# Batched opening normalisation, reordered GpSimd work and keys expanded by ScalarE in a four-layer gated cross-attention kernel

## The diff under test

The opening takes the statistics of all 32 tiles, one Newton chain for all, and then normalises five groups on VectorE and three on ScalarE, with two PSUM banks for the turned rows. In layers 1 and 3, ScalarE writes the expanded keys from PSUM in four reads, each scaled by one column of the head mask; GpSimd's expansion is gone and there are three buffers of expanded keys. In layer 3 the plus one of the softmax's sum goes from VectorE to ScalarE. GpSimd's running count comes one step later, and its scatters move to three of each four steps. TensorE runs four matmuls into the heads' bank, of which nothing is read, before it waits for the copied probabilities. In the expert blocks of layer 3 three of the first four weight gathers wait for the first block's rows, and positions are read one block ahead.

```diff
+            more = 1 if name == "ks_ready" else 0
+            return NT * sum(l < layer for l in USED_IN[name]) + more
...
-            g = group_at(u, 12)
+            g = group_at(u, 13)
             if g is not None:
                 at = CARRY[L] + 3 * g + 1
...
-                g = group_at(u, (16 if L == 1 else 13) + k)
+                g = group_at(u, (17 if L == 1 else 13) + min(k, 2))
...
             def heads(pe, t):
-                pe.wait_ge(sem["probs_t_ready"], n("probs_t_ready", t + 1))
-                pe.wait_ge(sem["vm_ready"], n("vm_ready", t + 1))
                 if t:
                     pe.wait_ge(sem["heads_ready"], n("heads_ready", t))
                 pe.sem_inc(sem["pe_passed"], 1)
+                for _ in range(4):
+                    pe.matmul(HT, const("ones"), w_attn(L, "q")[:, 0:64].unsqueeze(1).broadcast_to([P, 4, 64]), start=True,
+                              stop=True)
+                pe.wait_ge(sem["probs_t_ready"], n("probs_t_ready", t + 1))
+                pe.wait_ge(sem["vm_ready"], n("vm_ready", t + 1))
...
-                for dst, at, name, done in ((qt[t % 3], 0, "bq", "qs_ready"), (kt[t % 2], P, "bk", "ks_ready")):
...
+                for h in range(4):
+                    dst = kexp[t % 3].rearrange("p (b h t) -> p h b t", b=2, h=4)[:, h]
+                    src = XB[:, P:2 * P].rearrange("p (b t) -> p b t", b=2)
                     if L == 3:
-                        i = act.activation(dst, XB[:, at:at + P], ACT.Copy)
+                        i = act.activation(dst, src, ACT.Copy, scale=const("headmask")[:, h:h + 1])
                     else:
-                        i = act.activation(dst, XB[:, at:at + P], ACT.Identity, bias=col(f"{name}{L}"))
-                    i.then_inc(sem[done], 1)
+                        i = act.activation(dst, src, ACT.Identity, scale=const("headmask")[:, h:h + 1],
+                                           bias=key_bias[:, h:h + 1])
+                i.then_inc(sem["ks_ready"], 1)
...
+            def plus_one(act, t):
+                total = rs_sb[:, H:2 * H]
+                act.wait_ge(sem["exp_sum_ready"], n("exp_sum_ready", t + 1))
+                act.activation(total, total, ACT.Identity, bias=const("ones")[:, 0:1]).then_inc(sem["sum_plus_one"], 1)
...
                     if u < NT:
                         exponent(act, u)
+                    if L == 3 and 0 <= u - 1 < NT:
+                        plus_one(act, u - 1)
...
                 if L == 3:
-                    dve.tensor_scalar(total, total, 1.0, None, ALU.add).then_inc(sem["sum_plus_one"], 1)
                     dve.wait_ge(sem["sum_plus_one"], t + 1)
...
-                expand(pool, 0)
-                for u in range(NT + 16):
+                for u in range(NT + 18):
                     if 0 <= u - 2 < NT:
                         scale(pool, u - 2)
-                    if u + 1 < NT:
-                        expand(pool, u + 1)
...
             for b in range(4):
+                if L == 3 and b == 1:
+                    pool.wait_ge(sem["rows_loaded_0"], (n0 // 4 + 1) * 16)
                 gather_weights(b)
...
+        def start_dve(dve):
+
+            stats, moments, v, a, y, shifted = START
+            dve.wait_ge(sem["x_start_loaded"], 16)
+            for t in range(NT):
+                if t == GT:
+                    dve.wait_ge(sem["x_loaded"], 16)
+                i = dve.bn_stats(stats[:, 6 * t:6 * t + 6], x_tiles(t, 1))
+            i.then_inc(sem["ln_stats_done"], NG)
...
+            for g in START_DVE:
+                for t in range(g * GT, (g + 1) * GT):
+                    i = dve.tensor_scalar(xn_sb[:, t * D:(t + 1) * D], x_tiles(t, 1), moments[:, 2 * t:2 * t + 1],
+                                          y[:, t:t + 1], ALU.subtract, ALU.mult)
+                i.then_inc(sem["rows_normalised"], 1)
...
+            for g in range(NG):
+                if g + 1 in START_ACT:
+                    normalise(g + 1)
+                ln_act(act, g, bank(6 + g % 2), g * GT, GT)
```

More of the change, by code:

```diff
@@ L100 @@
 x_updated ln_stats_done ln_aggr_done ln_shifted ln_guessed newton_steps xn_centred xn_ready xn_turned xt_group_ready xt_tile_ready
-ctx_staged q_projected k_projected v_projected q_ready k_ready v_ready kexp_ready scores_ready
+ctx_staged q_projected k_projected v_projected q_ready k_ready v_ready scores_ready
 row_max_ready scores_centred exp_ready exp_sum_ready exp_recip_ready probs_ready probs_turned probs_t_ready
@@ L204, in flamingo @@
         qt = [cut(P) for _ in range(3)]
-        kt = [cut(P) for _ in range(2)]
-        kexp = [cut(512) for _ in range(2)]
+        key_bias = cut(4)
+        kexp = [cut(512) for _ in range(3)]
         vm_all = cut(5 * HP * 32)
@@ L645, in a0_pool @@
             steps(pool, 2, step, 2)
-        USED_IN = dict(qs_ready=(1, 3), ks_ready=(1, 2, 3), kexp_ready=(1, 3), biased_ready=(3,), bias_scaled=(3,),
+        USED_IN = dict(qs_ready=(1, 3), ks_ready=(1, 2, 3), biased_ready=(3,), bias_scaled=(3,),
                        vs_projected=(1, 3), vm_ready=(1, 3), scores_centred=(0, 1, 3), k_projected=(0, 2),
@@ L655, in past @@
         def past(layer, name):
-            return NT * sum(l < layer for l in USED_IN[name])
+            more = 1 if name == "ks_ready" else 0
+            return NT * sum(l < layer for l in USED_IN[name]) + more
         XB = bank(0)
@@ L753, in stream_dve @@
                 dve.wait_ge(sem["slots_found"], STREAM[L] + g + 1)
-            g = group_at(u, 13)
+            g = group_at(u, 14)
             if g is not None and L == 1:
@@ L765, in stream_act @@
                 act.activation(best, best, ACT.Exp, scale=-1.0).then_inc(sem["gates_ready"], 1)
-            g = group_at(u, 14)
+            g = group_at(u, 15)
             if g is not None and L == 1:
@@ L890, in scores @@
                 pe.wait_ge(sem["qs_ready"], n("qs_ready", t + 1))
-                pe.wait_ge(sem["kexp_ready"], n("kexp_ready", t + 1))
+                pe.wait_ge(sem["ks_ready"], n("ks_ready", t + 1))
                 if t:
@@ L898, in scores @@
                         i = pe.matmul(SB[64 * b:64 * b + 64, r, :], qt[t % 3][rows, 64 * b:64 * b + 64],
-                                      kexp[t % 2][rows, 256 * b:256 * b + 256], start=True, stop=True)
+                                      kexp[t % 3][rows, 256 * b:256 * b + 256], start=True, stop=True)
                 i.then_inc(sem["scores_ready"], 1)
@@ L968, in evict @@
                     act.wait_ge(sem["scores_ready"], n("scores_ready", t - 2))
-                if t > 1:
-                    act.wait_ge(sem["kexp_ready"], n("kexp_ready", t - 1))
                 act.sem_inc(sem["act_passed"], 1)
-                for dst, at, name, done in ((qt[t % 3], 0, "bq", "qs_ready"), (kt[t % 2], P, "bk", "ks_ready")):
+                if L == 3:
+                    i = act.activation(qt[t % 3], XB[:, 0:P], ACT.Copy)
+                else:
+                    i = act.activation(qt[t % 3], XB[:, 0:P], ACT.Identity, bias=col(f"bq{L}"))
+                i.then_inc(sem["qs_ready"], 1)
+                for h in range(4):
+                    dst = kexp[t % 3].rearrange("p (b h t) -> p h b t", b=2, h=4)[:, h]
+                    src = XB[:, P:2 * P].rearrange("p (b t) -> p b t", b=2)
                     if L == 3:
-                        i = act.activation(dst, XB[:, at:at + P], ACT.Copy)
+                        i = act.activation(dst, src, ACT.Copy, scale=const("headmask")[:, h:h + 1])
                     else:
-                        i = act.activation(dst, XB[:, at:at + P], ACT.Identity, bias=col(f"{name}{L}"))
-                    i.then_inc(sem[done], 1)
+                        i = act.activation(dst, src, ACT.Identity, scale=const("headmask")[:, h:h + 1],
+                                           bias=key_bias[:, h:h + 1])
+                i.then_inc(sem["ks_ready"], 1)
                 if t > 4:
@@ L1018, in program @@
                 act.wait_ge(sem["attention_zeroed"], {1: 1, 3: 2}[L])
+                if L == 1:
+                    act.activation(key_bias, const("headmask"), ACT.Copy, scale=col("bk1")).then_inc(sem["ks_ready"], 1)
+                    act.wait_ge(sem["ks_ready"], 1)
                 evict(act, 0)
                 evict(act, 1)
-                for u in range(NT + 11):
+                for u in range(NT + 12):
                     if 0 <= u - 2 < NT:
@@ L1098, in program @@
                         sem["bias_ready"], 1)
-                for u in range(NT + 10):
+                for u in range(NT + 11):
                     if 0 <= u - 4 < NT:
@@ L1126, in bias_of @@
                                    ALU.mult).then_inc(sem["bias_scaled"], 1)
[L1128 to L1136, removed]
             def scale(pool, t):
@@ L2130, in found_rows @@
             def found_rows(table, b):
-                return table[bass.ds(block_at(b), BW), :].rearrange("(u p) d -> p u d", p=P)
```

(75 more changed lines are left out.)

## The computation

```python
for L in range(4):
    xn = layernorm(x)
    # L 0: 16 heads of 64; L 1 and 3: 16 heads of 8; L 2: sampled keys
    q, k, v = xn @ Wq[L], ctx @ Wk[L], ctx @ Wv[L]
    # L 3 adds slope * distance to the scores and 1 to the softmax's sum
    x = x + tanh(g_xattn[L]) * (softmax(scores(q, k)) @ v @ Wo[L])
    x = x + tanh(g_ffn[L]) * experts[L](layernorm(x))   # routed
```

## Baseline

| what | time |
|---|---|
| measured | 2569.61 us (2564.58 to 2570.82) |
| profiled execution, its span | 2565.6 us, 2563.8 us |
| busy in the span | PE 1806.5, DVE 1325.5, POOL 999.5, ACT 818.8 us |
| 833 to 897 us (layer 1): busy of 64 | PE 46.72, DVE 42.78, POOL 35.13, ACT 33.53 us, granted clock 0.87 |
| 897 to 961 us (layer 1): busy of 64 | PE 44.90, DVE 33.92, POOL 34.87, ACT 32.14 us, granted clock 0.76 |
| 2150 to 2250 us (layer 3): busy of 100 | PE 65.76, DVE 75.22, POOL 68.95, ACT 38.80 us, granted clock 0.81 |
| 2200 to 2300 us: one scaling on POOL | 1904 ns, 11 of them; POOL idle before them 17.3 us for DVE's reciprocal |
| layer 3, load of the first expert block's rows | 8.43 us, from 2401.28 us |

### Its profile

The page is one execution under the profiler, slowest core; times in us unless marked ns, Lnnn a source line. Parts: engine busy times, 40 slices in busy tenths (PEclk is TensorE's granted clock), DMA queues, the critical chain, the costliest instruction groups (busy, mean ns, idle before and its releaser), DMA issues.

```text
span 2563.8 us, 47318 instructions
## 1 busy us (share of the span) xinstructions
PE 1806.5 (70%) x16686; PEld 1251.6 (49%) x16686; DVE 1325.5 (52%) x3090; ACT 818.8 (32%) x1384; POOL 999.5 (39%) x1630
## 2 busy tenths in 40 slices
PE   3999999810903776667955599995898846766592
PEld 2788887300902554444843233431555535544591
DVE  6666676030155655433469355652666667775211
ACT  1222222300301554311212577771122234443130
POOL 0344444036073556530241145552011166675324
PEclk9999999955955877579987799995999977776696
DMA  9600000011554000020733576761000000000372
GB/s 312 177 0 0 0 0 1 1 57 55 165 52 29 2 5 9 8 101 2 198 93 118 205 289 279 300 256 33 5 0 0 0 1 2 7 9 10 106 205 85
DMA packets 126575, 203.64 MB, mean 79 GB/s; under 512 B 24161, under 2 KB 107233, under 8 KB 121569
## 3 DMA queue, kind: packets, MB, share of 16 engines
q1 hardware_dynamic: 108880, 147.61, 16.4%
q0 software_dynamic: 17408, 53.84, 8.7%
q10 hardware_dynamic: 144, 0.34, 0.0%
HBM read 157.19 MB, written 44.56 MB: 79 GB/s over the span
## 4 chain that ended last, share of the span: by engine, by line
PE 34%; issue 20%; POOL 17%; DVE 16%; ACT 6%; DMA 5%; SPq 1%; POOLq 1%; DVEq 0%; ACTq 0%
PE ps L1919 4%; PE ps L1886 3%; PE ps L1899 2%; POOL slots_x L2086 2%; DMA arena<-fac_d 2%; ACT slab L1430 2%; PE ps L910 2%; POOL arena L1141 2%; POOL slab L2097 2%; PE ps L530 1%; PE ps L452 1%; DVE stats_sb L278 1%; PE ps L471 1%; PE ps L500 1%; PE ps L2216 1%
## 5 line engine op out<-in xcount | busy, mean ns | idle before, releaser
L396 PE MATMUL ps<-const_sb,xns_sb 128*128 128x128 f32 x192 | 48.5, 372 | 218.1 <-POOLq L2119 180.0
L910 PE MATMUL ps<-const_sb,arena 128*128 128x128 f32 x512 | 101.8, 364 | 111.7 <-POOL arena L1141 111.7
L1430 ACT ACTIVATE slab<-slab,const_sb 128x2560 f32<-128x2560 f32 x64 | 155.2, 2427 | 54.8 <-DMA arena<-fac_d 54.8
L1141 POOL TENSOR_TENSOR arena<-arena,rs_sb 128x1024 f32<-128x1024 f32 x64 | 121.7, 1901 | 122.5 <-DVE rs_sb L1089 105.4
L1345 PE MATMUL ps<-slab,arena 128*32 128x320 f32 x2048 | 154.3, 443 | 4.3 <-ACT slab L1430 4.2
L910 PEld LDWEIGHTS ps<-const_sb,arena 128*128 128x128 f32 x512 | 81.5, 189 | 143.6 <-issue 143.6
L2269 ACT ACTIVATE arena<-ps 128x512 f32<-128x512 f32 (+1 forms) x104 | 62.1, 597 | 265.6 <-PE ps L2206 265.6
L2216 PEld LDWEIGHTS ps<-slab,arena 128*128 128x128 f32 (+1 forms) x832 | 105.7, 193 | 79.5 <-DVE arena L2306 45.3
L396 PEld LDWEIGHTS ps<-const_sb,xns_sb 128*128 128x128 f32 x192 | 29.2, 182 | 234.6 <-issue 107.6
L992 ACT ACTIVATE arena<-ps 128x1024 f32<-128x1024 f32 x64 | 65.6, 1024 | 240.2 <-PE ps L910 240.2
L1965 ACT ACTIVATE arena<-ps,slab 128x256 f32<-128x256 f32 x160 | 67.2, 471 | 234.3 <-PE ps L1886 231.7
(11 more groups left out here) (294 smaller groups left out, 4682.9 us busy)
## 6 DMA issues: line engine op xcount, KB each, us to landing
slab<-pos_d SPq DMA_DIRECT2D x32, 2560.0 KB
regions<-zeros_sb SPq DMA_DIRECT2D x1, 19456.0 KB, 70.5
slab<-in_experts POOLq DMA_DIRECT2D x16, 578.0 KB, 4.2
arena<-regions SPq DMA_DIRECT2D x48, 128.0 KB, 3.2
regions<-slab SPq DMA_DIRECT2D x48, 128.0 KB
slots_x<-zeros_sb SPq DMA_DIRECT2D x1, 3072.0 KB, 27.5
slab<-in_wa SPq DMA_DIRECT2D x1, 2304.0 KB, 14.2
ctx_sb<-in_ctx_t SPq DMA_DIRECT2D x1, 2048.0 KB, 19.1
```

The costliest lines, as they stand in the source:

```text
L396: i = pe.transpose(out_ps[:, u * P:(u + 1) * P], xns_sb[:, u * D:(u + 1) * D], ident)
L910: i = pe.transpose(PTB[:, c * P:(c + 1) * P], ex[t % 3][:, c * P:(c + 1) * P], ident)
L1141: pool.tensor_tensor(e, e, rs_sb[:, (2 + t % 2) * H:(3 + t % 2) * H].unsqueeze(2).broadcast_to([P, H, S]), ALU.mult).then_inc(sem["probs_r ...
L1430: act.activation(h, h, ACT.Abs, scale=PLACE_SCALE, bias=const("minus_key")).then_inc(sem["distances_ready"], 1)
```

## Expected

It took VectorE alone to bound the opening, and a ring through VectorE, GpSimd, TensorE and ScalarE layers 1 and 3. Opening 15, layer 1 16, layer 3 24, expert rows 4: 59 us off, to 2511 us, range 2475 to 2545.

## Measured

Run time went down by 1.6%.

The changed kernel takes 2527.06 us (median, 2520.74 to 2528.71) against 2567.49 us of the kernel before in the same comparison: ratio 0.9838, interval 0.9815 to 0.986, 40 us less. The profiled execution took 2525.7 us, its span 2523.9 us.

What follows compares the result with a forecast made beforehand.

Steps and rivals of the forecast that it cites:

- The opening: Ahead of the first projection: batched statistics and one Newton chain start it at 34 us instead of 49.2, 15 us gained.
- GpSimd's held step: Layers 1 and 3: the scale waits 2.45 us for carry and scatter, which move away; 3.5 us less per four-tile group.
- ScalarE has the room.: Layers 1 and 3: the expansion of keys, 1.05 us per tile, leaves GpSimd for ScalarE, which can take it.
- The plus-one: Layer 3's softmax sum: costs VectorE 1.13 us for 16 elements; moved to ScalarE, some 2 us less per group.
- The sum for layer 3: Layer 3's streamed attention: about 3 us off per group of four tiles, times 8 groups, 24 us.
- The filler: Layers 1 and 3: four unread matmuls on TensorE, 1.73 us per tile, charged at 1 to 2 us per group.
- The slower outcome: Layers 1 and 3: doubled filler and the reciprocal's wait lengthen all 64 tiles by over 1 us; about 2585 us, chance 0.04.
- The expert rows: Layer 3's experts: holding back three weight gathers saves about 4 us of the 8.4 us first row load.

## Looking back

### Why the prediction was right on the sign and too large on the size

The main cause of the 40 us: the opening takes 14.7 us less, and GpSimd's running count and scatters left the step that has the Newton root. Undoing that reordering alone made the kernel 22 us slower (2549.12 us against 2527.06). What kept the gain from being 60 us is the other half of the change: with the expansion of keys put back on GpSimd alone, the kernel took 2506.24 us, 21 us less. ScalarE's masked reads cost about what they were booked to save.

The prediction had 59 us, or 2.3%, and gave 0.93 to a faster kernel. The gain is 1.6%, clear of the noise and about two thirds of that; whoever calls a change of under 2% "the same" lands where the prediction had put 0.03.

- **The opening.** The prediction had the first projection move from 49.2 to 34 us by batched statistics and one Newton chain. It starts at 34.44 us. The parts nearly balance: statistics and aggregations took 7.75 us behind the landing of x where 9.5 were booked, the chain 3.8 us where 3, the tail from the first normalised rows to the projection 12.1 us where 11. Little of the gain was lost later: layer 1's first scaling is still 13.5 us earlier (812.4 against 825.9 us).
- **GpSimd's held step.** The prediction counted 2.45 us per group for count and scatter, which is 39 us over 16 groups, as part of its 3.5 us. With the new order, and the expansion left on GpSimd, the two layers took 41.0 us less than before (483.9 against 524.9 us from first to last update of x; filler and ScalarE's plus-one included). This step was right in place, and its size agrees in the sum, but in part by luck: layer 1 gave 27.1 us and layer 3 13.9, where 19.6 were booked for each, and next to ScalarE's masked reads the same reordering was worth only 22.2 us.
- **"ScalarE has the room."** This is the step that failed. The prediction took one expansion of 1.05 us per group as gained, the rest of its 3.5 us and some 17 us in all, since ScalarE was busy for only 38.80 of 100 us. It didn't look at what stands behind the evictions in ScalarE's order. Four masked reads of 372 ns fill 1.13 us per tile in layer 3, and once per group the normalised rows come after them, with TensorE waiting: 46.4 us over both layers, against 21.9 us with the plain eviction. The move lengthened the two layers by 16.6 us (500.5 against 483.9 us), though some 1.05 x 64 = 67 us of GpSimd's work had left. A low busy share said nothing on it.
- **The plus-one.** The prediction read 1.13 us for 16 elements off a mean and booked up to 2 us per group for it. The trace before has the spread (minimum, median, maximum in ns):

```profile
L1084 DVE TENSOR_SCALAR rs_sb<-rs_sb x32: 174/175/3653, 2085.3 to 2354.2; 128x16 f32<-128x16 f32 x32
```

  The median is 175 ns; the mean was made by a few long ones of up to 3.65 us; layer 3 has six above 0.7 us, one in each of six groups' held steps. With the operation put back on VectorE in the changed kernel, the time was the same (2526.05 us) and the longest took 228 ns: with GpSimd's new order the long ones don't occur, so there was nothing left for the move to gain. What they cost the kernel before wasn't isolated.
- **The sum for layer 3.** The prediction's own terms, 3.5 and 2 us less 1 to 2 us of filler, make 3.5 to 4.5 us per group, or 28 to 36 us; it wrote 3 us and 24. Measured are 7.3 us, so in this layer the terms were further off than the forecast's 24 us shows.
- **The filler.** The prediction charged 1 to 2 us per group, 16 to 32 us in all, and priced the four matmuls at 1.73 us per tile; they were busy for 2.14 us (136.8 us over 64 tiles). In layer 3 they cost 7.5 us in the first eight tiles, ahead of the streamed groups, and nothing after. In layer 1 they lift the granted clock from 0.84 to 1.00 in one window of 64 us. Taking them out of both layers left the kernel at 2520.79 us, 6 us less, which is hardly clear of the noise: the faster clock bought nothing.
- **The slower outcome.** The prediction's way to about 2585 us was that filler and the reciprocal's wait for ScalarE's plus-one lengthen every one of 64 tiles by over 1 us. The plus-one exists in layer 3's 32 tiles only; the reciprocal waited 0.6 us for it per tile (6.7 us in 11 tiles), and undoing both in layer 3 gave 2524.74 us.
- **The expert rows.** 4 us forecast; the load went from 8.43 to 3.45 us, 5.0 us less. The way from the last update of x to this load shrank by another 4.1 us (30.6 to 26.5 us), and in all 9.9 us came off behind that update. That is read from the traces; no run undid this part alone.
- **What the prediction didn't see.** ScalarE's late rows held the group's step in the kernel before as well: moving them ahead of the exponentials took 34 us off it, and 28 us off the changed kernel. It is a second hold in series with GpSimd's. In the changed kernel it is why layer 3's step with the Newton root didn't shrink to the others: the step and the one ahead of it took 20.7 us from score bias to score bias before, 19.4 us after and 15.2 us with the rows first (means over the last five streamed groups; 18.1 us with GpSimd's expansion back).

In sum, the forecast for the two layers was 16 + 24 us; from first to last update they gave 17.1 + 7.3 us. Layer 1's agreement is partly luck: the order gave 27.1 us, more than was booked, and the masked reads took 10.0 back. What stays open is how the masked reads lose their 16.6 us. By the trace TensorE waits 24.5 us more for rows and 12.7 us less for GpSimd's scaling, a net 11.8 us. But in GpSimd's old order the masked reads cost nothing (522.7 us for the two layers, with filler and ScalarE's plus-one, against 524.9 before), and the new order with rows first and the expansion on GpSimd wasn't tried, so that they lose it by the late rows is argued and not shown.

The Trainium skill, "ScalarE: Activation LUTs", section "What ACT_TABLE_LOAD costs", states that every per-partition pointer operand adds about 93 ns to an ACTIVATE. This case agrees in kind and shows somewhat more for the masked read: 258 ns for the read of 128x128 without a pointer, 372 ns with the mask as scale. The masked read also writes in another layout, and what share of the 114 ns that has no run here separates. Splitting one eviction in four with a mask each pays that four times.

### What to carry to other kernels

Ask of an engine that is to get more work not how busy it is but who waits for the next thing in its order: here 67 us of work left GpSimd for a ScalarE that was idle for about half the time, and the two layers got 16.6 us longer. Count a held step through to its end, over all the holds that stand in series in it, and total each over the stage: a wait of 1.9 us in one step was 40 us over the 16 groups. And before a small operation's mean is booked as a gain, read its median, and ask what the few long ones ran beside.

### What the runs showed of the hardware

In the kernel before, the plus-one on 16 elements took 3.65 us in one step, from 2249.51 to 2253.16 us, while GpSimd ran three tensor operations back to back; it ended with the last of them. From the timeline of the kernel before, VectorE and then GpSimd:

```profile
2249.51 3.65 DVE L1084 TENSOR_SCALAR rs_sb<-rs_sb 128x16 f32<-128x16 f32 x1
...
2248.36 1.91 POOL L1141 TENSOR_TENSOR arena<-arena,rs_sb 128x1024 f32<-128x1024 f32 x1
2250.22 1.05 POOL L1133 TENSOR_TENSOR arena<-arena,const_sb 128x512 f32<-128x512 f32 x1
2251.23 1.90 POOL L1123 TENSOR_TENSOR arena<-const_sb,xn_sb 128x1024 f32<-128x1024 f32 x1
```

It was one of six: of the 32 plus-ones six took 0.72 to 3.65 us, each ran beside one to three of GpSimd's large tensor operations back to back, and each ended within 0.05 us of the end of the last of them. The other 26 ran beside no large one and took 0.17 to 0.20 us. Other operations of VectorE ran beside GpSimd's at their usual length (L1080's sum, 1.21 us, from 2248.27 us). The Trainium skill, "GPSIMD Engine Reference", section "1. Specifications", states that GpSimd shares its SBUF interfaces with VectorE and contends with VectorE's instructions in a two-port mode or with two SBUF inputs. The rows agree with a shared interface; that this operation ran in such a mode no run here shows.
